# Conv tiles in pairs, rows of 62 with their wrap inside, 112-pixel groups, a new order of issue

## The edit

The convolution goes in six steps (duos) of two tiles, over six PSUM banks, and so do the rounding, the correction and the add of the first image. Packing is one instruction for the middle and two for the wrapped columns, written straight into `pk`, whose rows and the planes' are 62 wide; `wrap` and its copies by ScalarE and the separate weighting of the sign are gone, and a column shift is one run per partition instead of 28 rows. Taps leave out the columns beyond the image's edge. Pixels are transposed in 7 groups of 112 instead of 8 of 98. Both images of a pair are loaded together, a period earlier against the store that frees the slot; all engines issue in a new order. GpSimd computes the first butterfly of every pair but the second half of the last one.

```diff
-RS = 60
-X0 = 2
-WS = 64
-RING = 4
-NJ = 4
-QJ = Q // NJ
-NG = 2 * NJ
+HALO = 3
+RS = HALO + W + HALO
+X0 = HALO
+RUN = (HH - 1) * RS + W
+DUOS = TILES // 2
+STEPS = VAR * DUOS
+GP = 4 * W2
+NG = 2 * Q // GP
...
# SyncE: a column shift, the load, and the order
-                        sp.dma_start(plane(pp, v)[g * GROUP:(g + 1) * GROUP, 1 + f * HH:1 + (f + 1) * HH, X0:X0 + W],
-                                     wrapv[f * C + g * GROUP:f * C + (g + 1) * GROUP, :, of:of + W]) \
+                        to = (1 + f * HH) * RS + X0
+                        sp.dma_start(planes[g * GROUP:(g + 1) * GROUP, pp, v, to:to + RUN],
+                                     pk[f * C + g * GROUP:f * C + (g + 1) * GROUP, of:of + RUN]) \
...
+                if pair >= SLOTS:
+                    for im in range(2):
+                        sp.wait_ge(s_st[im], 32 * (pair - SLOTS) + 32)
...
+                if 3 <= p + 1 < PAIRS:
+                    load(p + 1)
+                if p:
+                    row_shifts(p, 1)
+                    column_shifts(p, 2)
+                    row_shifts(p, 2)
+                    upper(p, 1)
+                    upper(p, 2)
+                store(p - 3, 0)
+                store(p - 3, 1)
+                base_plane(p + 1)
+                column_shifts(p + 1, 1)
...
# GpSimd
+            for l in range(PAIRS):
+                first_stage(l, 0, 0)
+                first_stage(l, 0, 1)
+                if l < PAIRS - 1:
+                    first_stage(l, 1, 0)
+                    first_stage(l, 1, 1)
+                add_identity(l, 0)
+                add_identity(l, 1)
...
# ScalarE
+            for p in range(-2, PAIRS + 3):
+                hidden(p - 2)
+                signs(p + 1, 1)
+                fuse(p - 1)
+                quotients(p, 2)
+                quotients(p, 3)
+                channel_map(p - 2)
+                keep_pixels(p - 1)
+                quotients(p, 4)
+                bands(p - 2, 0)
+                quotients(p, 5)
+                bands(p - 2, 1)
+                bands(p - 2, 2)
+                negative(p, 0)
+                bands(p - 2, 3)
+                spatial_map(p - 1)
+                negative(p, 1)
...
+                quotients(p + 1, 0)
+                channel_sums(p - 1)
+                quotients(p + 1, 1)
+                signs(p + 2, 0)
...
# VectorE: the packing and the order
-                nc.vector.tensor_scalar(sgn[:, 1, :], sgn[:, 1, :], PACK, None, ALU.mult).then_inc(s_bs, 1)
-                nc.vector.tensor_tensor(pk[:, :].rearrange("p (r c) -> p r c", c=RS)[:, :, X0:X0 + W],
...
+                for to, of, n in ((X0, 0, W), (0, W - HALO, HALO), (X0 + W, 0, HALO)):
+                    nc.vector.scalar_tensor_tensor(out=dst[:, :, to:to + n], in0=src[:, 1, :, of:of + n], scalar=PACK,
+                                                   in1=src[:, 0, :, of:of + n], op0=ALU.mult, op1=ALU.add).then_inc(s_pk, 1)
...
+            for p in range(-1, PAIRS + 3):
+                add_a(p, 1)
+                if p >= 0:
+                    pack(p + 1)
+                add_b(p, 0)
+                add_a(p, 2)
+                add_a(p, 3)
...
+                over_channels(p - 1)
+                add_b(p, 1)
+                add_b(p, 2)
+                add_a(p, 4)
+                add_a(p, 5)
...
+                prelu(p, 0)
+                weight_pixels(p - 1)
+                prelu(p, 1)
...
+                second_stage(p - 2, 0, 0)
+                second_stage(p - 2, 0, 1)
+                add_a(p + 1, 0)
+                channel_maxima(p - 1)
+                second_stage(p - 2, 1, 0)
+                second_stage(p - 2, 1, 1)
...
# TensorE
+                conv(p, 0)
+                conv(p, 1)
+                back(p - 2)
...
+                correct(p, 0)
...
+                fusion(p - 1)
+                hidden_layer(p - 2)
+                correct(p, 1)
+                conv(p, 2)
+                channel_layer(p - 2)
+                conv(p, 3)
+                correct(p, 2)
+                transposes(p - 1)
+                correct(p, 3)
+                conv(p, 4)
+                project(p - 2, 0)
+                conv(p, 5)
+                project(p - 2, 1)
+                correct(p, 4)
+                project(p - 2, 2)
+                correct(p, 5)
+                project(p - 2, 3)
+                spatial(p - 1)
```

More of the change, by code:

```diff
@@ L172, in build @@
         s_ready = sem("s_ready")
-        s_x = [[sem(f"s_x{k}{im}") for im in range(2)] for k in range(SLOTS)]
+        s_x = [sem(f"s_x{k}") for k in range(SLOTS)]
+        s_first = sem("s_first")
         s_sgn = sem("s_sgn")
-        s_bs = sem("s_bs")
         s_pk = sem("s_pk")
         s_e0 = [sem("s_e00"), sem("s_e01")]
-        s_wrap = sem("s_wrap")
         s_roll = [[sem(f"s_roll{pp}{v}") for v in (1, 2)] for pp in range(2)]
@@ L217, in plane, with duo_rows @@
             return planes[:, pp, v, :].rearrange("p (r c) -> p r c", c=RS)
-        wrapv = wrap[:, :].rearrange("p (r c) -> p r c", c=WS)
-        def tile_rows(pair, im, t):
-            return xin[:, pair % SLOTS, im, t * TN:(t + 1) * TN]
+        def duo_rows(pair, j):
+            t = j % DUOS * 2
+            return xin[:, pair % SLOTS, 0, t * TN:(t + 2) * TN]
         def live(pair):
@@ L237, in _, with load, load_first, base_plane @@
         def _(sp):
-            def load(pair, im):
+            def load(pair):
                 k = pair % SLOTS
+                if pair >= SLOTS:
+                    for im in range(2):
+                        sp.wait_ge(s_st[im], 32 * (pair - SLOTS) + 32)
                 for f in range(2):
[L241 to L247, removed]
+                    sp.dma_start(xin[f * C:(f + 1) * C, k, :, :], xv[f][:, 2 * pair:2 * pair + 2, :]).then_inc(s_x[k], 16)
+            def load_first(im, s):
+                for f in range(2):
+                    sp.dma_start(xin[f * C:(f + 1) * C, 0, im:im + 1, :], xv[f][:, im:im + 1, :]).then_inc(s, 16)
+            def base_plane(pair):
+                if not live(pair):
+                    return
+                pp = pair % 2
+                sp.wait_ge(s_pk, 3 * pair + 3)
+                if pair >= 2:
+                    sp.wait_ge(s_conv, STEPS * (pair - 2) + DUOS)
                 for f in range(2):
@@ L251, in plane0, with free_plane, column_shifts, row_shifts @@
                     sp.dma_start(planes[C:P, pp, 0, f * HH * RS:(f + 1) * HH * RS], src).then_inc(s_e0[pp], 16)
-            def row_shifts(pair, pp, v):
-                s = SHIFT[v]
+            def free_plane(pair, v):
+                if pair >= 2:
+                    sp.wait_ge(s_conv, STEPS * (pair - 2) + DUOS * (v + 1))
+            def column_shifts(pair, v):
+                if not live(pair):
+                    return
+                s, pp = SHIFT[v], pair % 2
+                free_plane(pair, v)
+                for g, of in ((2, X0 - s), (3, X0 + s)):
+                    for f in range(2):
+                        to = (1 + f * HH) * RS + X0
+                        sp.dma_start(planes[g * GROUP:(g + 1) * GROUP, pp, v, to:to + RUN],
+                                     pk[f * C + g * GROUP:f * C + (g + 1) * GROUP, of:of + RUN]) \
+                          .then_inc(s_roll[pp][v - 1], 16)
+            def row_shifts(pair, v):
+                if not live(pair):
+                    return
+                s, pp = SHIFT[v], pair % 2
                 src, dst = planes[:, pp, 0, :], planes[:, pp, v, :]
                 down, up = slice(0, GROUP), slice(GROUP, 2 * GROUP)
-                if v == 1:
-                    sp.wait_ge(s_e0[pp], 32 * (pair - pp) + 64)
+                free_plane(pair, v)
+                sp.wait_ge(s_e0[pp], 64 * (pair // 2) + 64)
                 for g, to, of, n in ((down, 1 + s, 1, H - s), (down, 1, 1 + H - s, s),
@@ L264, in row_shifts, with upper, store @@
                       .then_inc(s_roll[pp][v - 1], 16)
[L266 to L271, removed]
-                        sp.dma_start(plane(pp, v)[g * GROUP:(g + 1) * GROUP, 1 + f * HH:1 + (f + 1) * HH, X0:X0 + W],
-                                     wrapv[f * C + g * GROUP:f * C + (g + 1) * GROUP, :, of:of + W]) \
-                          .then_inc(s_roll[pp][v - 1], 16)
-            def upper(pair, pp, v):
-                sp.wait_ge(s_roll[pp][v - 1], 64 * (pair - pp) + 128)
+            def upper(pair, v):
+                if not live(pair):
+                    return
+                pp = pair % 2
+                sp.wait_ge(s_roll[pp][v - 1], 128 * (pair // 2) + 128)
                 sp.dma_start(planes[C:P, pp, v, 0:H * RS], planes[0:C, pp, v, RS:(H + 1) * RS]) \
                   .then_inc(s_dup[pp][v - 1], 16)
-            def store(pair, im):
-                sp.wait_ge(s_out, 2 * pair + ORDER.index(im) + 1)
+            def store(pair, i):
+                if not live(pair):
+                    return
+                im = ORDER[i]
```

(151 more changed lines are left out.)

351 lines of the change are left out of this document (122 added, 229 removed).

## What the kernel has to compute

```
x: (32, 64, 56, 56) f32
s  = sign(x + bias0)
y  = conv3x3(s, wb0) + conv3x3(shift4(s, 1), wb1) + conv3x3(shift4(s, 3), wb2)  # wb = mean|w| * sign(w)
     # shift4: four groups of 16 channels, rolled down, up, right, left (cyclic) by the amount
z  = prelu(batchnorm(y) + x + bias1) + bias2
wav      = haar_dwt(z)                                  # 256 channels of 28x28
fused    = relu(bn1(conv1x1(wav, fusion_w)))            # 64 channels
spatial  = sigmoid(conv7x7([mean_c(fused), max_c(fused)])) * fused
ch_map   = sigmoid(mlp(mean_hw(spatial)) + mlp(max_hw(spatial)))
bands    = relu(bn2(conv1x1(ch_map * spatial, proj_w))) # 4 x 64 channels
out      = haar_idwt(bands) + z
```

## Baseline

| what | before |
|---|---|
| time, median of 3 | 698.48 us |
| the profiled execution: its own time / span | 700.67 us / 698.9 us |
| busy: PE, DVE, ACT, POOL | 494.3, 489.8, 336.3, 232.0 us |
| granted TensorE clock, mean | 0.866 |
| DMA packets; of them under 512 B | 82598; 66438 |
| share of 16 DMA engines, queue 1 | 63.7% |
| chain that ended last | SPq 33%, DMA 25%, PE 16%, ACT 10%, issue 8%, DVE 5%, POOL 3% |

### One profiled run, no edit

The page is one execution under the profiler, slowest core; times in us unless marked ns, Lnnn a source line. Parts: engine busy times, 40 slices in busy tenths (PEclk is TensorE's granted clock), DMA queues, the critical chain, the costliest instruction groups (busy, mean ns, idle before and its releaser), DMA issues.

```text
span 698.9 us, 11554 instructions
## 1 busy us (share of the span) xinstructions
PE 494.3 (71%) x4688; PEld 240.8 (34%) x4688; DVE 489.8 (70%) x472; ACT 336.3 (48%) x502; POOL 232.0 (33%) x108
## 2 busy tenths in 40 slices
PE   0372879797779685868878786877778686794740
PEld 0231344344334342423434342433334242442310
DVE  2360656798879695867759887877759785888744
ACT  5231446655545545535555555545455553553430
POOL 2000000427262514425251524426251423535682
PEclk9885889999989998987979899989979998998755
DMA  8988853626859575675849576675948477561334
GB/s 229 170 178 142 166 105 52 107 43 110 213 99 215 92 171 137 117 188 91 220 75 212 114 143 172 101 200 93 220 75 210 106 134 185 77 165 48 89 72 116
DMA packets 82598, 95.28 MB, mean 136 GB/s; under 512 B 66438, under 2 KB 66830, under 8 KB 82544
## 3 DMA queue, kind: packets, MB, share of 16 engines
q1 hardware_dynamic: 82544, 94.53, 63.7%
HBM read 27.98 MB, written 25.69 MB: 77 GB/s over the span
## 4 chain that ended last, share of the span: by engine, by line
SPq 33%; DMA 25%; PE 16%; ACT 10%; issue 8%; DVE 5%; POOL 3%; POOLq 0%; ACTq 0%; DVEq 0%
DMA xin<-in_x 15%; SPq L263 9%; SPq L272 9%; PE cv L749 9%; SPq L241 8%; DMA planes<-planes 7%; SPq L284 4%; ACT wrap L394 3%; PE lb L825 3%; DVE res L677 2%; DMA planes<-pk 2%; ACT band L402 2%; POOL half L356 2%; ACT spt L418 2%; PE lb L791 1%
## 5 line engine op out<-in xcount | busy, mean ns | idle before, releaser
L749 PE MATMUL cv<-planes,wl 128*64 128x392 f16 x2304 | 266.4, 370 | 54.3 <-DMA planes<-pk 35.8
L364 POOL TENSOR_TENSOR res<-res,xin 128x1568 f32<-128x1568 f32 x30 | 106.8, 3560 | 305.1 <-DVE res L677 305.1
L749 PEld LDWEIGHTS cv<-planes,wl 128*64 128x64 f16 x2304 | 130.1, 119 | 180.9 <-issue 80.7
L479 ACT ACTIVATE qb<-cv 128x392 f16<-128x392 f32 x192 | 93.2, 491 | 178.2 <-PE cv L749 178.2
L624 DVE SCALAR_TENSOR_TENSOR xin<-cv,scale,xin 128x392 f32<-128x392 f32 x192 | 117.5, 619 | 78.7 <-PE cv L757 77.7
L356 POOL TENSOR_TENSOR half<-band 128x784 f32<-128x784 f32 x64 | 121.2, 1923 | 148.3 <-ACT band L402 148.3
L825 PE MATMUL lb<-spa,wps 64*64 64x392 f32 x512 | 69.0, 618 | 75.8 <-ACT band L402 57.7
L633 DVE SCALAR_TENSOR_TENSOR xin<-qb,bscale,xin 128x1568 f32<-128x1568 f16 x48 | 106.5, 2219 | 0.0
L383 ACT ACTIVATE sgn<-xin,pr 128x1568 f16<-128x1568 f32 x32 | 51.2, 1601 | 82.1 <-DMA xin<-in_x 76.8
L677 DVE SCALAR_TENSOR_TENSOR res<-half,obias 128x784 f32<-128x784 f32 x64 | 70.2, 1143 | 11.1 <-POOL half L356 11.1
L662 DVE TENSOR_TENSOR spt<-spt,sig 98x1024 f32<-98x1024 f32 x16 | 41.7, 2608 | 41.3 <-ACT sig L436 41.3
(11 more groups left out here) (76 smaller groups left out, 278.8 us busy)
## 6 DMA issues: line engine op xcount, KB each, us to landing
xin<-in_x SPq DMA_DIRECT2D x64, 392.0 KB, 7.4
out<-res SPq DMA_DIRECT2D x64, 392.0 KB, 4.8
planes<-pk SPq DMA_DIRECT2D x64, 210.0 KB, 3.7
planes<-planes SPq DMA_DIRECT2D x32, 420.0 KB, 4.1
planes<-wrap SPq DMA_DIRECT2D x128, 49.0 KB, 3.1
planes<-planes SPq DMA_DIRECT2D x32, 103.1 KB, 2.8
planes<-planes SPq DMA_DIRECT2D x32, 99.4 KB, 3.8
xin<-in_wnat SPq DMA_DIRECT2D x1, 864.0 KB, 9.7
```

The costliest lines, as they stand in the source:

```text
L364: nc.gpsimd.tensor_tensor(res[:, im, :], res[:, im, :], xin[:, l % SLOTS, im, :], ALU.add).then_inc(s_out, 1)
L479: nc.scalar.activation(qb[:, n, :], cv[:, n % RING, 0:TN], ACT.Copy, scale=STEP / PACK).then_inc(s_q, 1)
L749: one = nc.tensor.matmul(cv[f * C:(f + 1) * C, bank, 0:TN].rearrange("p (r w) -> p r w", w=W), wl[:, v, k, :], pl[:, row:row + TR, col:col ...
```

## On the chip

Change in run time: -6.8%.

The kernel after takes 649.57 us (median of 4 runs, 646.25 to 655.24), the kernel before in the same comparison 698.79 us (694.25 to 704.76): a ratio of 0.932, 95% interval 0.923 to 0.942. The profiled execution took 646.25 us, its span is 644.4 us. Over the four runs the time goes with TensorE's granted clock: 646.25 us at 0.885, 655.24 at 0.853.

The account below looks back on a forecast made before the run. VectorE was to bound, TensorE close behind: 28.3 us a pair plus contention and waits, a period of about 35 us. 12.7 + 15 x 35 + 110 = 648, taken as 643 us, range 612 to 672.

Parts of the forecast that it names:

- The period before is a loop of transfers: SyncE's queue before: load, signs, pack, wrap copies and shifts, store, next load set the period, 38.4 us a pair.
- Column shifts in long runs also remove most small packets: Column-shift transfers: long runs were to remove most small packets; no time was given for it.
- VectorE bounds afterwards, with GpSimd's contention on top: Kernel after: VectorE bounds at 28.3 us a pair plus contention with GpSimd, TensorE close behind.
- The adds save 1.2 us a pair: VectorE's adds from PSUM: twelve of 0.62 us (7.4) become six of an estimated 1.03 (6.2).
- Packing costs an estimated 1.1 us more: VectorE's packing: an estimated 1.1 us more a pair, within its 28.3 us.
- 4 to 5 us of further contention: VectorE beside GpSimd, at identity adds with pack and first butterfly with prelu: 4 to 5 us a pair of further waits.
- 1 to 3 us in which VectorE waits for TensorE or ScalarE, and so a period of about 35: VectorE in each period: 1 to 3 us of waits for TensorE or ScalarE, giving a period of about 35 us.
- The sum: Whole kernel: 12.7 + 15 x 35 + 110 = 648 us, taken as 643 us.
- the early pairs 5 us or so, from free loads: First pairs: should gain from the free loads, a reason for taking 643 us instead of 648.
- The strongest way to the other side: Queues waiting in turn, every GpSimd wait in that loop: period 39.5 us, time 715 us; slower by over 1% given 0.04.

## Review

### Why the prediction was right in its time and in the main in its bound, and which step was mis-sized

The main cause: before the change a loop through SyncE's in-order queue set the period of 38.4 us (load, signs, pack, shifts, store, next load), and the change took the load out of it and broke up the rest. ScalarE's signs waited 76.8 us for input loads before and 4.7 after. Moving only the stores and loads ahead of the shift-by-3 copies in the kernel before took it from 699.9 to 661.9 us, that is 38 us, beside the 49 us of the whole change. That kernel and the changed one differ in nearly everything else, so the 12 us between them are of other causes, and were not taken apart; the 38 us say what the load's place is worth alone, not that the rest is worth exactly 12. The load was not put back in its old place in the changed kernel.

Point by point:

- *The period before is a loop of transfers.* Right in the main. Besides the run above, cutting GpSimd's butterfly to a fourteenth, which frees VectorE, moved the old kernel only from 701.8 to 690.1 us, while in the changed one it is worth 62.5 us. But the loop was told with one link too few: it had the pack lead to the wrap copies. In the trace of before the pack has ended at 311.60 us, and the wrap copies start at 316.92, since a rounding stands ahead of them in ScalarE's queue and waits for TensorE's convolution (start us, us, instruction, idle before):

```profile
310.62 0.98 DVE L541 TENSOR_TENSOR pk<-sgn 128x1568 f16<-128x1568 f16 x1 [4.61 <-ACT sgn L383]
...
315.63 0.50 ACT L479 ACTIVATE qb<-cv 128x392 f16<-128x392 f32 x1 [3.86 <-PE cv L749]
316.03 1.01 ACT L418 COPY spt<-lb 98x1024 f32<-98x1024 f32 x1
316.92 1.91 ACT L394 COPY wrap<-pk 128x1568 f16<-128x1568 f16 x3
```

- *Column shifts in long runs also remove most small packets.* The packets under 512 B fell from 66438 to 8616, but the transfers did not get cheaper: queue 1 took 63.7% of the 16 engines over 698.9 us and 68.2% over 644.4, which is 445 and 439 us, for 94.5 and 96.2 MB. The Trainium skill (DMA: Bandwidth & Descriptors, "Why small descriptors are slow (HBM only)") says that copies within SBUF do not suffer from small descriptors; by that, the trace agrees. No term of the sum stood on it.
- *VectorE bounds afterwards, with GpSimd's contention on top.* Right in the main: 62.5 us went when GpSimd's butterfly was made short, and 21 us when half of it was given to VectorE (628.1 us), although VectorE then had 28 us more to do. VectorE is busy 31.7 us of every full period, that is 84 to 90% of it. But TensorE is in that loop too, and the forecast had it only close behind. Three of the eleven full periods, counted from pack to pack, show it (us; the clock is the granted one, where 1.00 is 2.4 GHz and 0.50 is 1.2 GHz):

| start | length | VectorE busy | its wait for the last rounding | matmuls of the fifth duo | clock in these / in the period |
|---|---|---|---|---|---|
| 272.54 | 35.13 | 31.66 | 1.55 | 2.22 | 1.00 / 1.00 |
| 307.67 | 36.69 | 31.66 | 3.13 | 3.76 | 0.56 / 0.91 |
| 381.03 | 37.71 | 31.66 | 4.15 | 4.13 | 0.50 / 0.86 |

  VectorE's work is the same in each; the period is longer by what it waits for TensorE's convolution and ScalarE's rounding of it.
- *The adds save 1.2 us a pair.* In busy time 1.3 (117.5 to 96.0 us, over 16 pairs). It is not what made the kernel faster: with the adds in single tiles again it took 648.8 us, no difference that can be measured, and at the same granted clock a period was 0.1 us longer. Two adds back to back take 1.15 us against 1.03 for one. The Trainium skill (Perfetto Trace Analysis, "Optimizing Scalar/DVE Operations") gives about 125 ns of busy overhead for a VectorE access to PSUM; the 0.12 us here agree.
- *Packing costs an estimated 1.1 us more; 4 to 5 us of further contention.* Both came out about so. Alone the pack's three instructions take 2.16 us for 0.98 before, 1.2 more; as GpSimd's second identity add runs beside it once the pipeline is full, it takes 4.73. The excess over the times alone, summed over pack, prelu, weighting, second stage and the second image's add, is 107 us or 6.7 a pair. Reckoned alike it was 47 us or 2.9 before. (The separate weighting of the sign had 25 us more, but the sum had taken out its whole 2.1 us a pair.) So 3.8 us of stretching came on top, and with the 1.8 us a period that VectorE waits for GpSimd's butterfly it is 5.6. The terms of VectorE's own time add up to 28.1 us (30.6 - 2.1 - 1.2 - 0.3 + 1.1), not 28.3; with the 4 to 5 the forecast had 32.3 to 33.3 busy, and measured are 512.2 us in all, 32.0 a pair.
- *1 to 3 us in which VectorE waits for TensorE or ScalarE, and so a period of about 35.* This is the step that was mis-sized. VectorE idles 54 us in the 400 us from 126 us on, 13.6%, or 5.0 us of a full period, which is 36.6 us in the mean. 3.0 of them are the wait for the last rounding (33.5 us in eleven periods, 1.55 to 4.15 each), at the upper edge; the 1.8 for GpSimd's butterfly had no term of their own. The 3.0 come from the convolution: with two duos in four banks, the fifth duo waits for the add of the third, which stands behind the stretched pack and another add. TensorE idles 3.65 us there in each of the eleven periods, in eight of them the duo then runs at a lower granted clock, and the rounding comes that much later. The description of the change took six banks for granted, and so this tie was not counted. No run removed it, so what it is worth alone is not shown.
- *The sum.* The forecast was 12.7 us to the first pack, 15 periods of 35, and 110 from the last pack to the end. In the profiled execution the packs start from 12.5 to 531.6 us, 34.6 us a pair, and 112.8 us follow. The eleven full periods take 36.6 us, 1.6 more than forecast, and the first four only 29.1, as GpSimd's butterflies start at 108.4 us. The forecast gave the early pairs 5 us or so, from free loads; they gained over 20. The two errors cancelled, and that 643 came so near to the 649.6 measured is in part luck.

The strongest way to the other side, a period of 39.5 us with every GpSimd wait in the loop of band, butterfly, second stage, channel maximum, hidden layer and convolution, did not come. Waits that fit such a loop are there, in a period of 36.6 us: VectorE's 1.8 us for the butterfly, and TensorE's 24.0 us in 14 waits for the channel maximum. No run takes this loop apart from the tie through the four banks.

### What to carry to other kernels

Where a chain of waits runs through the queue that issues DMAs, look first at the order in that queue: one block of stores and loads moved a few places was worth 5.6% here. While such a loop held the period, relief of VectorE and GpSimd was worth little (7 to 12 us here), and the same relief was worth 62.5 us once the loop was gone; so measure a saving again after the bound has moved. When the bound has become VectorE, count GpSimd's instructions with VectorE instructions of two SBUF inputs beside them as VectorE's own time. And lay periods of one trace side by side: here VectorE's busy time was the same in all and the length was not, which showed that TensorE was in the loop.

### What the runs showed of the hardware

VectorE and GpSimd take turns. Beside GpSimd's butterfly a prelu of 1.84 us takes 3.22, and a weighting of 1.08 us 2.73, and four GpSimd instructions of 1.84 us take 12.11; VectorE's add with one input in PSUM takes 1.018 to 1.035 us in all 96 cases, whatever GpSimd does. The Trainium skill (SBUF — State Buffer, "SBUF: two separate sides") calls the port pair of the two an exclusive lock, taken by a VectorE instruction with two SBUF inputs (against a GpSimd one that reads SBUF) or by a GpSimd one for the whole of it; by that, the trace agrees. As for the size, 62.5 of 650 us hang on GpSimd's butterfly, which VectorE waits behind.

The same idle time did not always end at the same clock: after the 3.65 us that TensorE waits ahead of the fifth duo, the granted clock over that duo was 1.00 in three of the eleven full periods, 0.56 to 0.72 in four and 0.50 in four, and its 24 matmuls took 2.2, 3.0 to 3.8 and 4.1 us.

Fewer and longer runs did not make the copies within SBUF cheaper: a column shift landed 3.1 us after its issue in rows of 112 bytes and 3.4 us after it in one run a partition (medians, with other transfers beside them), and the transfers of the whole kernel kept the DMA engines busy for 445 and 439 us.
